# A selective-scan layer and an FFN in one kernel: norms applied by ScalarE, softplus sum by GpSimd, last FFN layer in token rows, a new order of issue

## What was changed

VectorE no longer applies the norm of `o1` and the final one: GpSimd makes a shift (minus mean times reciprocal root) in two more small operations, and ScalarE applies both as scale and bias. The last add of softplus goes from VectorE to GpSimd. The last FFN layer takes the hidden rows as the stationary side and so comes out with tokens on the partitions; the scaling by `s3` on ScalarE and the turn on TensorE are gone, and `w3` is scaled once by GpSimd. The weights test stages its data in tiles of the FFN, its subtractions run on GpSimd, its largest value crosses partitions by a DMA, and TensorE's branch stands behind the first 1.5 sequences. Constants are loaded in two sets. The order of issue of every engine is new; there is a head, a loop of five double steps, and a tail, all written out. `h1` remains a whole float32 layer in both kernels.

```diff
-ROOT_STEPS = {"pre": 8, "o1": 2, "x2": 3, "fin": 2}
+ROOT_STEPS = {"pre": 8, "o1": 4, "x2": 3, "fin": 4}
...
-            def result(s, ahead):
...
-                act.wait_ge(l4_ready, b + 1)
-                wait(act, out_stored, b * 16)
-                nc.scalar.activation(yf[:, :], work[0][:, :], ACT.Identity, scale=s3[:, 0:1]).then_inc(yf_ready, 1)
...
+            def o1_normed(s, ahead):
+
+                if s.has(ahead):
+                    b = s.i + ahead
+                    act.wait_ge(rstd_done["o1"], (b + 1) * ROOT_STEPS["o1"])
+                    for t in range(TT):
+                        nc.scalar.activation(o1[:, t, :], o1[:, t, :], ACT.Identity, scale=rstd["o1"][:, t:t + 1],
+                                             bias=shift["o1"][:, t:t + 1]).then_inc(o1n_ready, 1)
+
+            def finish(s, ahead):
+
+                if s.has(ahead):
+                    b = s.i + ahead
+                    act.wait_ge(rstd_done["fin"], (b + 1) * ROOT_STEPS["fin"])
+                    wait(act, out_stored, b * 16)
+                    for t in range(TT):
+                        nc.scalar.activation(out_t[:, t, :], work[0][:, t * DM:(t + 1) * DM], ACT.Identity, scale=rstd["fin"][:, t:t + 1],
+                                             bias=shift["fin"][:, t:t + 1]).then_inc(yn_ready, 1)
...
             def step(s):
-                second_gelus(s, -2, range(1, 4))
+                second_gelus(s, -2, [3])
                 exp_table()
-                decays(s, 0, [4])
+                decays(s, 0, range(4, 6))
+                softplus_logs(s, 0, 1)
                 gated_rows(s, -1, 1)
-                result(s, -2)
-                softplus_parts(s, 0, 1)
-                softplus_logs(s, 0, 1)
                 normed_rows(s, 1)
-                decays(s, 0, range(5, 11))
+                decays(s, 0, range(6, 9))
+                finish(s, -2)
+                o1_normed(s, -1)
+                decays(s, 0, [9])
...
@@ gpsimd @@
+            def add_logs(s, ahead, c):
...
+                pool.wait_ge(series_done, (q + 1) * 3)
+                pool.wait_ge(relu_ready, q + 1)
+                nc.gpsimd.tensor_tensor(delta[:, c, :], delta[:, c, :], sp_ln[:, :], ALU.add).then_inc(delta_ready, 1)
...
-                if norm == "x2":
-                    nc.gpsimd.tensor_scalar(nmean_x2[:, :], mv[norm][:, :, 0], 0.0, -1.0, ALU.add, ALU.mult).then_inc(rstd_done[norm], 1)
+                shifted = nmean_x2 if norm == "x2" else shift[norm]
+                nc.gpsimd.tensor_scalar(shifted[:, :], mv[norm][:, :, 0], 0.0, -1.0, ALU.add, ALU.mult).then_inc(rstd_done[norm], 1)
+                if norm != "x2":
+                    pool.wait_ge(rstd_done[norm], b * ROOT_STEPS[norm] + 3)
+                    nc.gpsimd.tensor_tensor(shifted[:, :], shifted[:, :], rstd[norm][:, :], ALU.mult).then_inc(rstd_done[norm], 1)
...
             def step(s):
-                lower_first_gelus(s, -2, [3])
                 products(s, -1, range(13, 16))
+                both_norms(s, 1)
                 products(s, 0, range(0, 3))
+                add_logs(s, 0, 1)
                 root(s, -2, "fin", yn_ready)
                 root(s, -1, "o1", o1n_ready)
                 add_x2(s, -2)
@@ vector @@
-            def rows_normed(norm, b, to, rows, ready):
-                dve.wait_ge(rstd_done[norm], (b + 1) * ROOT_STEPS[norm])
-                for t in range(TT):
-                    nc.vector.tensor_scalar(to[:, t, :], rows[:, t, :], mv[norm][:, t, 0:1], rstd[norm][:, t:t + 1],
-                                            ALU.subtract, ALU.mult).then_inc(ready, 1)
...
-                dve.wait_ge(series_done, q * 3 + 3)
-                dve.wait_ge(relu_ready, q + 1)
-                nc.vector.tensor_tensor(delta[:, c, :], delta[:, c, :], sp_ln[:, :], ALU.add).then_inc(delta_ready, 1)
...
             def step(s):
-                delta_u(s, 0, 0)
-                units(s, 0, range(0, 2))
                 gate(s, -1, 1)
                 units(s, 0, range(2, 4))
+                deltas(s, 0, 1)
+                result_stats(s, -2)
                 add_residual(s, -1)
-                result_stats(s, -2)
                 o1_stats(s, -1)
-                deltas(s, 0, 1)
-                finish(s, -2)
-                o1_normed(s, -1)
                 units(s, 0, [4])
                 x2_stats(s, -1)
                 units(s, 0, range(5, 7))
...
                 units(s, 0, range(9, 16))
+                delta_u(s, 1, 0)
+                units(s, 1, range(0, 2))
@@ tensor @@
-                        whole_layer(work[0], w3, hid_a, 0).then_inc(l4_ready, 1)
-
-                def turn_result(s, ahead):
-
-                    if s.has(ahead):
-                        pe.wait_ge(yf_ready, s.i + ahead + 1)
-                        turn(work[0], yf[:, :].rearrange("p (t q) -> p t q", t=TT)).then_inc(yt_ready, 1)
+                        pe.wait_ge(w3_scaled, 1)
+                        for t in range(TT):
+                            for k in range(HC):
+                                done = mm(work[0][:, t * P:(t + 1) * P], hid_a[:, k, t * P:(t + 1) * P], w3[:, k, :], start=k == 0, stop=k == HC - 1)
+                        done.then_inc(yt_ready, 1)
...
             pe.wait_ge(setup_done, SETUP)
-
-
-            pe.wait_ge(lorow_ready, 1)
-            nc.tensor.transpose(work[1][0:1, 0:P], lo_row[:, 0:1], ident[:, :]).then_inc(lorows_ready, 1)
+            first, _ = steps(True)
+            first(Step(0, 0))
+
             pe.wait_ge(loall_ready, 1)
```

More of the change, by code:

```diff
@@ L49, in has, with first @@
         return not self.fixed or 0 <= self.i + ahead < BATCH
+    def first(self, ahead):
+        return self.fixed and self.i + ahead == 0
     def slot(self, ahead):
@@ L264, in store_out, with load_split @@
                     sp.dma_start(batch_of(out_of, s, ahead), out_t[:, :, :]).then_inc(out_stored, 16)
[L266 to L269, removed]
+            def load_split(s, ahead):
+                if s.first(ahead):
+                    sp.wait_ge(raw_stored, 16 * len(split_shapes))
+                    for n in split_shapes:
+                        sp.dma_start(w_r[n][:, :, :].bitcast(F32), raw[n]).then_inc(w_loaded, 16)
@@ L278, in _, with tail @@
+            def tail(s):
+                load_wide(s, -2, range(5, 7))
+                store_out(s, -4)
+                load_wide(s, -2, [7])
+                load_residual(s, -2)
+                store_rows(s, -1)
+                load_wide(s, -1, range(0, 7))
+                store_out(s, -3)
+                load_wide(s, -1, [7])
+                load_residual(s, -1)
+                store_out(s, -2)
+                store_out(s, -1)
             sp.dma_start(xh[:, :, :], x_of[0, 0]).then_inc(x_loaded, 16)
+            for to, source in early:
+                sp.dma_start(to, source).then_inc(early_loaded, 16)
@@ new lines, in weights_upper, with late_constants @@
+            def weights_upper(s, ahead):
+                if s.first(ahead):
+                    act.wait_ge(w_loaded, 16 * len(split_shapes))
+                    for n in split_shapes:
+                        nc.scalar.activation(stage_hi[n], w_r[n][:, :, :].bitcast(F32), ACT.Copy).then_inc(w_hi, 1)
+            def late_constants(s, ahead):
+                if s.first(ahead):
+                    act.wait_ge(late_loaded, LATE)
+                    stand(act, act_passed)
+                    act.wait_ge(lomax_ready, len(split_shapes))
+                    stand(act, act_passed)
@@ new lines, in head @@
+                decays(s, 2, range(6, 9))
+                finish(s, 0)
+                o1_normed(s, 1)
+                decays(s, 2, [9])
+                x_conv_silu(s, 3, 0)
+                x_conv_silu(s, 3, 1)
+                z_silus(s, 3, range(0, 2))
+                copy_x_dbl(s, 3)
+                upper_rows(s, 1)
+                softplus_parts(s, 3, 0)
+                gates(s, 1, [0])
+                exp_table()
+                softplus_logs(s, 3, 0)
+                gates(s, 1, range(1, 4))
@@ new lines, in head @@
+            def head(s):
+                pre_root(s, 0)
+                both_norms(s, 0)
+                weights_lower(s, 0)
+                add_logs(s, 0, 0)
+                pre_root(s, 1)
+                both_norms(s, 1)
+                scale_last(s, 0)
+                products(s, 0, range(0, 3))
+                add_logs(s, 0, 1)
+                products(s, 0, range(3, 9))
+                add_logs(s, 1, 0)
+                outer_norm(s, 0)
+                pre_root(s, 2)
+                products(s, 0, range(9, 16))
+                both_norms(s, 2)
+                products(s, 1, range(0, 3))
+                add_logs(s, 1, 1)
+                root(s, 0, "o1", o1n_ready)
+                add_x(s, 0)
+                products(s, 1, [3])
+                root(s, 0, "x2", xf_ready)
+                x2_normed(s, 0)
+                products(s, 1, range(4, 9))
+                add_logs(s, 2, 0)
```

(239 more changed lines are left out.)

594 lines of the change are left out of this document (498 added, 96 removed).

## What the kernel has to compute

```python
def _L0_attn_ref(x, ...):
    residual = x
    xn = _layernorm(x, norm_w, norm_b)
    x_ssm, z = jnp.split(xn @ W_in, 2, axis=-1)
    # depthwise convolution over time, 4 taps, then silu -> x_conv
    dt_low, B_mat, C_mat = jnp.split(x_conv @ W_x, [DT_RANK, DT_RANK + D_STATE], axis=-1)
    delta = jax.nn.softplus(dt_low @ W_dt + b_dt)
    y = _selective_scan(x_conv, delta, -jnp.exp(A_log), B_mat, C_mat, D)
    # h = exp(dt*A) * h + dt*B*u ; y = sum(h*C) + u*D
    return residual + (y * _silu(z)) @ W_out

def _L0_ffn_ref(x, ...):
    h = jax.nn.silu(_tlin(x, w1_w, w1_s)) * _tlin(x, w2_w, w2_s)
    h = jax.nn.gelu(_tlin(h, h1_w, h1_s), approximate=False)
    h = jax.nn.gelu(_tlin(h, h2_w, h2_s), approximate=False)
    return _tlin(h, w3_w, w3_s)

x = L0_attn_x
x = x + _layernorm(_L0_attn_ref(_layernorm(x), ...))
x = x + _layernorm(_L0_ffn_ref(_layernorm(x), ...))
```

## Baseline

| | |
|---|---|
| median of 3 runs | 1382.99 us (1382.75 to 1385.63) |
| the profiled execution's own time | 1381.13 us |
| its span | 1379.3 us, 17822 instructions |
| PE busy | 1104.5 us (80%) |
| PEld busy | 725.1 us (53%) |
| DVE (VectorE) busy | 1215.7 us (88%) |
| ACT (ScalarE) busy | 910.4 us (66%) |
| POOL (GpSimd) busy | 951.1 us (69%) |
| mean granted TensorE clock | 0.912 |

### Profiler output for the unedited kernel

One profiled execution on the slowest core, in us unless ns is written; L12 is line 12 of the kernel. 1 busy time (PEld: TensorE's weight loads), 2 busy tenths in 40 slices (PEclk: granted clock), 3 DMA queues, 4 the chain that ended last, 5 costly groups with the idle time before them and its releaser, 6 DMA issues. The chain is left out here.

```text
span 1379.3 us, 17822 instructions
## 1 busy us (share of the span) xinstructions
PE 1104.5 (80%) x4801; PEld 725.1 (53%) x4801; DVE 1215.7 (88%) x1454; ACT 910.4 (66%) x1268; POOL 951.1 (69%) x788
## 2 busy tenths in 40 slices
PE   0675898899989798898889888897888889885855
PEld 0343555565656564565555555564555556564522
DVE  2499999999999999999999999999999999998620
ACT  2672677867667676866667786766667686674534
POOL 2366786868687776868687685868678686766521
PEclk9785999999999999999999999999999999997969
DMA  5525042333416052333415143341604343340000
GB/s 171 197 105 208 24 169 93 130 123 117 153 56 214 23 172 92 129 122 101 168 49 179 58 133 118 116 152 55 213 17 154 114 129 122 95 167 15 0 8 9
DMA packets 64341, 154.23 MB, mean 112 GB/s; under 512 B 4896, under 2 KB 30176, under 8 KB 63968
## 3 DMA queue, kind: packets, MB, share of 16 engines
q1 hardware_dynamic: 64272, 153.50, 32.9%
HBM read 148.24 MB, written 6.82 MB: 112 GB/s over the span
## 5 line engine op out<-in xcount | busy, mean ns | idle before, releaser
L506 POOL TENSOR_TENSOR state<-state,bc_wide 128x1024 f32<-128x1024 f32 x256 | 614.4, 2408 | 174.5 <-DVE state L672 172.5
L672 DVE TENSOR_TENSOR_SCAN state<-decay,b_in 128x1024 f32<-128x1024 f32 x256 | 585.3, 2286 | 27.8 <-DVE b_in L666 5.2
L307 ACT ACTIVATE decay<-delta,a_neg 128x512 f32<-128x512 f32 (+1 forms) x512 | 323.8, 709 | 21.0 <-DVE delta L742 14.5
L666 DVE TENSOR_TENSOR b_in<-du,bc_wide 128x1024 f32<-128x1024 f32 x256 | 314.6, 1229 | 7.1 <-DMA bc_wide<-bc_rows 0.5
L852 PE MATMUL y<-ident,state 128*128 128x128 f32 x2048 | 288.8, 296 | 32.2 <-POOL state L506 32.0
L852 PEld LDWEIGHTS y<-ident,state 128*128 128x128 f32 x2048 | 259.7, 154 | 89.7 <-POOL state L506 51.7
L870 PE MATMUL work<-hid_a,h 128*128 128x512 f32 x512 | 228.5, 600 | 9.0 <-DVE hid_a L762 8.8
L870 PEld LDWEIGHTS work<-hid_a,h 128*128 128x128 f32 x512 | 95.4, 191 | 122.3 <-issue 108.7
L294 ACT ACT_TABLE_LOAD x92 | 118.0, 1283 | 19.6 <-DMA s<-in_s 18.0
L449 ACT ACTIVATE hid_a<-work,hs 128x512 f32<-128x512 f32 x64 | 44.0, 688 | 120.3 <-PE work L886 120.2
L940 PE MATMUL work<-xn_t,w_conv 128*128 128x512 f32 x256 | 116.8, 610 | 0.9 <-ACT xn_t L336 0.9
(11 more groups left out here) (99 smaller groups left out, 1458.0 us busy)
## 6 DMA issues: line engine op xcount, KB each, us to landing
bc_wide<-bc_rows SPq DMA_DIRECT2D x128, 1024.0 KB, 6.8
xh<-in_x SPq DMA_DIRECT2D x16, 256.0 KB, 2.8
x_res<-in_x SPq DMA_DIRECT2D x16, 256.0 KB, 3.1
out<-out_t SPq DMA_DIRECT2D x16, 256.0 KB, 5.5
h<-in_h SPq DMA_DIRECT2D x1, 1024.0 KB, 5.3
h_r<-h_raw SPq DMA_DIRECT2D x1, 1024.0 KB, 6.9
bc_rows<-dbl SPq DMA_DIRECT2D x16, 64.0 KB, 1.6
w_raw<-in_w SPq DMA_DIRECT2D x2, 256.0 KB, 3.6
```

The source lines that it names most:

```text
L307: nc.scalar.activation(decay[:, u % A_SLOTS, k, k:], delta[:, c, k:], ACT.Exp, scale=a_neg[:, c, n:n + 1]).then_inc(decay_ready, 1)
L506: nc.gpsimd.tensor_tensor(state[:, slot, :, :], state[:, slot, :, :], bc_wide[:, g, 1, :, :], ALU.mult).then_inc(prod_ready, 1)
L666: nc.vector.tensor_tensor(b_ps[:, :, :], du_ps[:, :].unsqueeze(1).to_broadcast([P, PAIR, SEQ]), bc_wide[:, g, 0, :, :], ALU.mult).then_inc ...
L672: nc.vector.tensor_tensor_scan(both[0], both[1], both[2], 0.0, ALU.mult, ALU.add).then_inc(scan_done, 1)
```

## Expected

The prediction took VectorE, busy 382.49 of 400 us, to set the steady pace. Its terms summed as 1383 - 76 - 10 + 29 = 1326 us, stated as 1323 us, 8 times in 10 between 1298 and 1352 us.

## On the chip

Change in run time: -3.0%.

The changed kernel took 1344.64 us (median of 4 runs, 1336.21 to 1349.92) against 1384.31 us before (median of 4); the ratio is 0.970, 95% interval 0.968 to 0.973. That is about 40 us, 2.9%, faster. Its runs lie wider apart than those of before (14 us against 3 us); the profiled one took 1336.21 us.

The account below looks back on a forecast made before the run.

Parts of the forecast that it names:

- VectorE's work: Steady part: two norms (32.2 and 21.8 us) and the softplus sum (22.2 us) leave VectorE, 76.2 us, nearly all on the path.
- new wait: Between the statistics of o1 and x2: hand-over of 5 to 6 us against a 3.5 us unit, 1.8 us a sequence, 29 us.
- the start: Before the first transposes, which ran at 32.33 us behind the weights test and all constants: 8 us less.
- the end: At the kernel's end, where a scaling and a turn go: 2 us less.
- the step to 1323: The terms summed to 1326 us, but the prediction stated 1323 us, giving no reason.
- The rival of the prediction: The hand-over meets GpSimd and ScalarE queues and TensorE's order; VectorE waits 6 us each sequence, 1393 us; slower had chance 0.04.

## Afterwards

### Why the prediction was right, and which of its terms were off

The kernel went from 1384.3 to 1344.6 us. The prediction said 1323 us with a range of 1298 to 1352, and gave 94% to faster: the direction, the main mechanism and the range held, and the centre was 22 us too low. Its terms were 76 us off for VectorE's work, 29 us on for a new wait, 8 us off at the start and 2 us at the end; they add up to 1326 us, and the step to 1323 had no reason beside it.

**Main cause.** VectorE sets the pace of the steady part, and the change took two norms and the softplus sum from it, 76 us of work. Of that about 45 us were paid back or never lay on the path, so that the stretch from the first to the last scan got 31 us shorter; a start that begins earlier gave 14.5 us more. That each us of VectorE's work counts where it has no wait beside it was shown by putting the softplus sum alone back on VectorE: an undisturbed sequence (one without a long `du` and without one of the small waits told below) took 76.2 instead of 74.9 us, 1.3 us more for 1.4 us of work. The kernel as a whole took 25.6 us longer for 22.5 us of work, but that agreement is in part chance: another group of VectorE's instructions, `du`, took 13.3 us less in that run, and a wait that TensorE's order set took 8.9 us more. That work counts for nothing where VectorE waits was shown by putting the final norm alone back: 21.9 us of work, an undisturbed sequence took 74.9 us as without it, and the kernel 1335.8 instead of 1338.3 us.

**VectorE's work, predicted 76 us less: right in size, but not all on the path.** The three groups are gone, and sequences that nothing disturbs show it: between the fourth and the fifth scan of a sequence 8.6 us instead of 12.6, around the second half's softplus 9.3 instead of 10.1. Of the 76 us 70.6 lay between the first and the last scan. The rest lay outside, most of it with the last norms, where a chain through all engines sets the end. A whole undisturbed sequence went from 77.4 to 74.9 us, 2.5 us less, where the prediction has 4.8 less and 1.8 given back, 3.0.

**The new wait, predicted 29 us: right in its mechanism, a little high in size.** The prediction laid out the hand-over (statistics of o1, small operations on GpSimd, norm on ScalarE, sum on GpSimd) at 5 to 6 us against a unit of 3.5 us on VectorE, and charged 1.8 us a sequence. The hand-over measured 5.2 us, the unit 3.7 and the wait 1.6 us. That 29.5 us of waiting came out in all is partly luck: 24.4 us lay between the first and the last scan, and the other 5.1 are the one wait of the last sequence, where VectorE has no unit to do; there the statistics of x2 began 5.4 us after the end of those of o1 in the kernel before as well, so it cost nothing. The norm on ScalarE was put at 1.4 us for its four 128x128 pieces and took 1.65 us, 0.48 us for one by itself; GpSimd's shift took 0.20 us for each of its two operations. The Trainium skill, page "ScalarE: Activation LUTs", section "What ACT_TABLE_LOAD costs", gives 186 ns and 0.833 ns a column, 93 ns more for each pointer operand, and an overlap of 93 ns: an estimate from that page is 0.48 us for one with scale and bias by pointer and 1.64 us for four. By that rule, the trace agrees for this norm; the final norm, which reads PSUM, took less, 1.50 us for four.

**The start, predicted 8 us less: measured 14.5 us.** The first scan ran at 44.1 us instead of 58.65. The mis-sized term was the wait for constants, which alone shrank by 9.3 us, since the first set is issued ahead of the copies of the weights and nothing waits for the second. The test gave 3 us, and the roots on GpSimd and the norm behind them 2.4 us. When VectorE, ScalarE and TensorE were made to wait for the second set too, the first scan moved from 43.4 to 56.5 us. The kernel took 13.9 us longer by the two profiled runs, 8.9 us by the medians and 6 us by the ratios to the kernel before, so not all of the 13 us is shown to count.

**The end, predicted 2 us less: nothing.** From the last scan to the end it took 83.7 instead of 83.3 us. Scaling and turn are gone, which brings the last statistics 1.3 us closer to the start of the last layer, but the shift on GpSimd and the slower norm on ScalarE took 0.7 us of that back: from the start of the last layer to the issue of the last store it is 10.15 instead of 10.75 us. About 1 us was lost ahead of the last layer, and no run here says where.

**What the prediction did not have: `du` against GpSimd's products.** `du` is the tile delta times x_conv, one instruction of VectorE per half of a sequence, both operands in SBUF. It took 27.1 us in all before and 36.2 us after, 39.0 in a second profile. The excess sits in 5 or 6 of 32 instructions of 3.2 to 3.6 us instead of 0.7. Each ends 0.56 us after the last of four products (the state times C) that GpSimd runs back to back. When the fourth product was made to wait for `du`, no `du` took over 1.06 us, their sum was 25.0 us, and the kernel took 1326.05 us (ratio to before 0.955, where the changed kernel has 0.967 to 0.970). So the long `du` cost 12 us or more. The kernel before had the effect as well, in 4 instructions of 2.0 us, each behind a single product and with about 1 us of idle time ahead of it:

```profile
510.79 2.37 POOL L506 TENSOR_TENSOR state<-state,bc_wide 128x1024 f32<-128x1024 f32 x1 [0.56 <-DVE state L672]
511.68 2.04 DVE L751 TENSOR_TENSOR du<-delta,x_conv 128x512 f32<-128x512 f32 x1 [0.97 <-issue]
```

In the changed kernel GpSimd runs four products in a row just there. The softplus sum that it took over, and its place in GpSimd's order, have a part in that: with the sum back on VectorE one `du` of 32 was long, and with the sum left on GpSimd, but an order of issue that puts it behind the root of o1, also one. So of the 22 us that the sum's move took off VectorE, about 9 came back in `du`, in the order of issue that the change gave it. The Trainium skill, page "SBUF — State Buffer", section "Who interferes with whom", says that a VectorE instruction with two SBUF inputs contends with a GpSimd instruction that reads SBUF, and that the loser blocks fully. By that rule, the traces agree, with the 0.56 us between the end of the product and the end of `du`. The section also lets the order of issue decide who blocks; here the traces differ, and the measurement decides: in the eleven long instances `du` had started 0.36 to 0.77 us before the third product ended, and the fourth went first all the same.

**Where the 22 us went.** Against the prediction's steady 47 us (76 less 29), 31 were measured: `du` took 9, and the part of the work outside the scans 5.6; in return the wait was 4.6 us smaller between the scans. Of the remaining 6 us 3.6 are overlap: the instructions taken from VectorE had been busy 70.6 us, but consecutive ones overlap in the trace, and they had moved it on by only 67.0 us. The wait at `xf_lo`, a step of VectorE behind the turn of the FFN's input, has 2.4 us more; smaller changes cancel. The start returned 6.5 us, the end took 2.4, the step from 1326 to 1323 took 3, and the profiled run of the kernel before was 2 us faster than its median. That leaves the profiled run at 1336.2 us, 13 us above the forecast. The other 8 us are the distance from that run to the median of the first four; the same kernel measured again had a median of 1338.3 us. How often `du` lands badly differed between its two profiles (5 and 6 times), which would spread the times, and the three slowest of its eight runs had the lower granted clocks (0.921 to 0.928 against 0.929 to 0.933). But the slowest runs have no trace, and which of the two made them slow is not shown.

**The rival of the prediction**, 1393 us by a wait of 6 us each sequence and by TensorE's order, did not come: the wait was 1.6 us, and TensorE, busy 343.5 of 400 us in the stretch from 500 to 900 us, never held a scan up for more than 2.2 us in all.

### What to carry to other kernels

Work taken off the busiest engine is worth its time only where that engine has no wait beside it. Count the length of the new hand-over against what the engine has to do meanwhile, and put work into the hole first; here the final norm could have stayed on VectorE: put back alone, it left an undisturbed sequence at 74.9 us. When the two-operand work of VectorE and a row of GpSimd instructions meet, look at the longest instance of each group, not only at its mean: one wait that kept the fourth product back made the kernel 12 us faster.

### What the runs showed of the hardware

- A VectorE multiplication of 128x512 with both operands in SBUF (0.67 us alone) stretched to 3.2 to 3.6 us beside back-to-back GpSimd products of 2.33 us each. In the 23 long instances in the profiles of the changed kernel and its variants it began 0.32 to 0.77 us before the end of a product, the next product went first, and it ended 0.56 us after that one. Wherever it began 0.2 to 0.3 us before the end of a product, it took its turn and was done in 0.76 to 0.85 us. Between 0.44 and 0.47 us both happened (five instances took their turn, in 1.00 to 1.02 us), and at 0.76 us as well (one, in 1.32 us). So the moment at which it begins doesn't settle alone who goes next, and over 2 us hang on it.
- The other direction shows at the start. While VectorE subtracted two 128x2048 tiles in SBUF (24.90 to 27.19 us, before), a GpSimd multiplication of 128x4 took 1.76 us; after, with VectorE idle, it took 0.20 us. Timeline of the kernel before, then of the kernel after:

```profile
24.90 2.29 DVE L781 TENSOR_TENSOR h_lo<-h_r,h_hi 128x2048 f32<-128x2048 f32 x1 [1.03 <-ACT h_hi L491]
25.49 1.76 POOL L546 TENSOR_TENSOR r<-r,rstd_pre 128x4 f32<-128x4 f32 x1
```

```profile
15.09 0.20 POOL L817 TENSOR_TENSOR r<-r,rstd_pre 128x4 f32<-128x4 f32 x1
```
